# An LSTM layer in 13 sweeps: inputs as pairs of fp16 parts, other load order, h kept as integers, guards at the end

### What does this kernel compute?

```
xW = x @ Wx + b
for t in range(512):
    a = xW[t] + h @ Wh
    i, f, o = sigmoid(a[0:256]), sigmoid(a[256:512]), sigmoid(a[512:768])
    g = tanh(a[768:1024])
    c = f * c + i * g
    h = o * tanh(c)
    out[t] = x[t] + h
```

### What was edited?

- x and Wx are each split into a high and a low fp16 part. Sweep 0 uses high times high only. The other three products are added by fp16 matmuls in sweeps 1 to 4, 7 and 8, for two gates each.
- Both blocks of x are first in their queue. Wx comes as two transfers of 128 whole rows (before: four of 512-byte pieces), one from SyncE's queue and one from ScalarE's, and so does Wh.
- In the 16-bit sweeps h is written as a 16-bit integer, h times 1024, by a scalar_tensor_tensor. Differences of such integers are exact, so S and its additions are gone; the changes of h are fp16 also in the fp32 sweeps, and the change of sweep 0 is a copy.
- The making of the parts of Wx and x, and that of the low part of Wh, stand at other turns of DVE.
- The end: x is added to h on DVE (yT) and no longer by TensorE; the check's error is taken over both blocks at once from what TensorE sums; squares for the guards are made by 32 matmuls after y's, and more input squares by ACT.

The core of the diff:

```diff
+REST = {1: (1, 0, (G, O)), 2: (1, 0, (I, F)), 3: (0, 1, (G, O)), 4: (0, 1, (I, F)), 7: (1, 1, (G, O)), 8: (1, 1, (I, F))}
 ORDER = [G, O, I, F]
 BANK_ENDS = (O, F)
 LOW_FROM = 4
-LOW_FIRST = [4, 5]
+LOW_FIRST = [5, 6]
+LOW_TO = 9
...
+    def pe_rest_of_x(pe, b, m):
+        if m in REST:
+            wx_part, x_part, gs = REST[m]
+            for target in range(C):
+                pe.wait_ge(main.gate_done[b][target], 2 * (m + 1))
+                for g in gs:
+                    for k in range(KD):
+                        nc.tensor.matmul(z_of(b, target, g), gate_w(wx_parts[wx_part], k, g, target),
+                                         x_parts[x_part][b][:, k, :], start=False, stop=True, skip_group_check=True)
...
+    def pe_squares(pe):
+        pe.wait_ge(main.gate_done[1][0], 2 * SWEEPS)
+        late = [[sent(m, c, slice(2 + r * P, 2 + (r + 1) * P)) for c in range(C) for r in range(ROWS)]
+                for m in (SWEEPS - 3, SWEEPS - 2)]
+        wx_blocks = [wx_parts[0][:, k, n * P:(n + 1) * P] for k in range(KD) for n in range(GATES * C)]
+        for n, blocks in enumerate(late + [wx_blocks]):
+            for i, each in enumerate(blocks):
+                mm = nc.tensor.matmul(SQUARES_BANK[:, n * P:(n + 1) * P], each, each, start=n == 0 and i == 0,
+                                      stop=i == len(blocks) - 1, skip_group_check=True)
+        mm.then_inc(squared, 1)
...
+    def pe_y(pe, s, sweeps, b, c):
         pe.wait_ge(s.gate_done[0][b], 2 * sweeps)
+        pe.wait_ge(s.yT_made[b][c], 1)
         for r in range(ROWS_B):
-            nc.tensor.matmul(Y_BANK[b][:, r * HID:(r + 1) * HID], ident[:, :], x_rows[:, b * ROWS_B + r, :],
-                             start=r == 0, stop=False, skip_group_check=True)
-        for c in range(C):
-            pe.wait_ge(s.H_made[b][c], sweeps)
-            for r in range(ROWS_B):
-                at = 2 + (b * ROWS_B + r) * P
-                mm = nc.tensor.matmul(Y_BANK[b][:, r * HID + c * P:r * HID + (c + 1) * P],
-                                      H_of(SWEEPS - 1, c, slice(at, at + P)), half_ident[:, :], start=False, stop=True,
-                                      skip_group_check=True)
+            at = (b * ROWS_B + r) * P
+            mm = nc.tensor.matmul(Y_BANK[b][:, r * HID + c * P:r * HID + (c + 1) * P], yT[c][:, at:at + P],
+                                  half_ident[:, :], start=True, stop=True, skip_group_check=True)
...
+    def act_x_high(act, b):
+        act.wait_ge(xT_made, b + 1)
+        nc.scalar.activation(x_parts[0][b][:, :, :].rearrange("p k t -> p (k t)"), XT_BANK[b],
+                             ACT.Copy, scale=PART_UP).then_inc(x_high_made, 1)
...
-            nc.vector.tensor_tensor(out=H_16[:, m, c, own(b)], in0=gate_of(gates_16, b, c, O),
-                                    in1=tanh_16[c][:, span(b)], op=ALU.mult).then_inc(s.H_made[b][c], 1)
+            nc.vector.scalar_tensor_tensor(out=H_int[:, m, c, own(b)], in0=gate_of(gates_16, b, c, O),
+                                           scalar=H_UP * (FINE if m == CHEAP - 1 else 1.0), in1=tanh_16[c][:, span(b)],
+                                           op0=ALU.mult, op1=ALU.mult).then_inc(s.H_made[b][c], 1)
         else:
-            nc.vector.tensor_tensor(out=H_of(m, c, own(b)), in0=gate_of(gates, b, c, O),
-                                    in1=tanh_cell[c][:, span(b)], op=ALU.mult).then_inc(s.H_made[b][c], 1)
+            nc.vector.scalar_tensor_tensor(out=H_of(m, c, own(b)), in0=gate_of(gates, b, c, O), scalar=H_UP,
+                                           in1=tanh_cell[c][:, span(b)], op0=ALU.mult,
+                                           op1=ALU.mult).then_inc(s.H_made[b][c], 1)
...
+        if m == 0:
+            nc.vector.tensor_copy(sent(m, c, t), H_int[:, m, c, t]).then_inc(done, 1)
+        elif m < CHEAP - 1:
+            nc.vector.tensor_tensor(out=sent(m, c, t), in0=H_int[:, m, c, t], in1=H_int[:, m - 1, c, t],
                                     op=ALU.subtract).then_inc(done, 1)
...
-            dve.wait_ge(S_added[b][c], m - 1)
-            nc.vector.tensor_tensor(out=sent(m, c, t), in0=H_of(m, c, t), in1=S[c][:, t],
-                                    op=ALU.subtract).then_inc(done, 1)
...
-    def dve_S(dve, m, b, c):
-        dve.wait_ge(main.delta_made[b][c], m)
-        if m > 1:
-            dve.wait_ge(S_added[b][c], m - 1)
-        t = own_and_h0(b) if m in (1, CHEAP, CHEAP + 1) else own(b)
-        nc.vector.tensor_tensor(out=S[c][:, t], in0=H_16[:, 0, c, t] if m == 1 else S[c][:, t], in1=sent(m, c, t),
-                                op=ALU.add).then_inc(S_added[b][c], 1)
+    def dve_wx_high(dve, c, k):
+        dve.wait_ge(wx_in[k], 16)
+        columns = [w[:, k, :].rearrange("p (g n) -> p g n", g=GATES)[:, :, c * P:(c + 1) * P] for w in (wx_parts[0], wx)]
+        nc.vector.tensor_scalar(out=columns[0], in0=columns[1], scalar1=PART_UP, scalar2=None,
+                                op0=ALU.mult).then_inc(wx_high_made[c], 1)
+    def dve_wx_low(dve, k):
+        for c in range(C):
+            dve.wait_ge(wx_high_made[c], KD)
+        nc.vector.scalar_tensor_tensor(out=wx_parts[1][:, k, :], in0=wx[:, k, :], scalar=PART_UP,
+                                       in1=wx_parts[0][:, k, :], op0=ALU.mult,
+                                       op1=ALU.subtract).then_inc(wx_low_made, 1)
+    def dve_x_low(dve, b):
+        dve.wait_ge(xT_copied, b + 1)
+        dve.wait_ge(x_high_made, b + 1)
+        nc.vector.scalar_tensor_tensor(out=x_parts[1][b][:, :, :], in0=xT[b][:, :, :], scalar=PART_UP / UP,
+                                       in1=x_parts[0][b][:, :, :], op0=ALU.mult,
+                                       op1=ALU.subtract).then_inc(x_low_made, 1)
+    def dve_wh_round(dve, k):
+        dve.wait_ge(wh_in[k], 16)
+        nc.vector.tensor_scalar(out=wh_round[:, k, :], in0=wh[:, k, :], scalar1=FP16_MOST, scalar2=-FP16_MOST,
+                                op0=ALU.min, op1=ALU.max).then_inc(wh_round_made[k], 1)
...
+    def dve_low_H(dve, b, c):
+        t = own(b)
+        dve.wait_ge(main.H_made[b][c], LOW_FROM + 1)
+        nc.vector.tensor_scalar(out=low_H[:, c, t], in0=H_int[:, LOW_FROM, c, t], scalar1=2.0 / H_UP, scalar2=None,
+                                op0=ALU.mult).then_inc(low_H_made[b][c], 1)
...
+    def dve_yT(dve, s, sweeps, b, c):
+        dve.wait_ge(s.H_made[b][c], sweeps)
+        dve.wait_ge(xT_copied, b + 1)
+        nc.vector.scalar_tensor_tensor(out=yT[c][:, span(b)], in0=xT[b][:, c, :], scalar=2.0 / UP,
+                                       in1=H_of(SWEEPS - 1, c, own(b)), op0=ALU.mult,
+                                       op1=ALU.add).then_inc(s.yT_made[b][c], 1)
+    def dve_error(dve, c):
         for b in range(BLOCKS):
-            dve.wait_ge(S_added[b][c], TRACKED - 1)
-        nc.vector.tensor_tensor(out=S_all[c][:, :], in0=SUM_BANK[c], in1=S[c][:, 2:LEN],
-                                op=ALU.add).then_inc(S_all_made, 1)
-    def dve_error(dve, b, c):
-        dve.wait_ge(main.H_made[b][c], SWEEPS)
-        dve.wait_ge(S_all_made, c + 1)
-        nc.vector.scalar_tensor_tensor(out=error[c][:, span(b)], in0=H_of(SWEEPS - 1, c, own(b)), scalar=0.5,
-                                       in1=S_all[c][:, span(b)], op0=ALU.mult,
-                                       op1=ALU.subtract).then_inc(main.delta_made[b][c], 1)
+            dve.wait_ge(main.H_made[b][c], SWEEPS)
+        dve.wait_ge(sent_summed, c + 1)
+        nc.vector.scalar_tensor_tensor(out=error[c][:, :], in0=H_of(SWEEPS - 1, c, slice(2, LEN)), scalar=0.5 * H_UP,
...
+    def dve_squares(dve):
+        dve.wait_ge(squared, 1)
+        nc.vector.tensor_reduce(squares[:, 0:3], SQUARES_BANK[:, 0:3 * P].rearrange("p (n c) -> p n c", n=3), axis=AX.X,
+                                op=ALU.max).then_inc(squares_found, 1)
+    def dve_squares_weighed(dve):
+        dve.wait_ge(weights_made, 9)
+        dve.wait_ge(inputs_squared, BLOCKS + 4)
+        dve.wait_ge(squares_found, 1)
+        nc.vector.tensor_tensor(out=worst_unit[:, EXTRA:EXTRA + 9], in0=squares[:, :],
+                                in1=squares_weights[:, :], op=ALU.mult).then_inc(main.worst_found, 1)
...
+    def load_wx(eng, k):
+        eng.dma_start(wx[:, k, :], Wx[k * P:(k + 1) * P, :]).then_inc(wx_in[k], 16)
     with es, nc.Block() as block:
         @block.sync
@@ -522,19 +617,10 @@
                 sp.dma_start(x_rows[:, r0:r0 + ROWS_B, :],
                              x[b * W:(b + 1) * W, :].rearrange("(r p) d -> p r d", p=P)).then_inc(x_in[b], 16)
-            def load_wx(c):
-                columns = [Wx.rearrange("(k p) (g n) -> p k g n", p=P, g=GATES)[:, k, :, c * P:(c + 1) * P]
-                           for k in range(KD)]
-                for k in range(KD):
-                    at = wx[:, k, :].rearrange("p (g n) -> p g n", g=GATES)[:, :, c * P:(c + 1) * P]
-                    sp.dma_start(at, columns[k]).then_inc(wx_in[c], 16)
```

(141 more changed lines are left out.)

237 lines of the change are left out of this document (120 added, 117 removed).

### Where does the old version spend its time?

One profiled execution on the slowest core, in us unless ns is written; L12 is line 12 of the kernel. 1 busy time (PEld: TensorE's weight loads), 2 busy tenths in 40 slices (PEclk: granted clock), 3 DMA queues, 4 the chain that ended last, 5 costly groups with the idle time before them and its releaser, 6 DMA issues.

```text
span 124.3 us, 1756 instructions; the slowest of 8 cores (123.6 to 124.3 us)
## 1 busy us (share of the span) xinstructions
PE 86.5 (70%) x560; PEld 61.7 (50%) x560; DVE 98.0 (79%) x262; ACT 88.1 (71%) x192; POOL 4.9 (4%) x24
## 2 busy tenths in 40 slices
PE   5659999976666666888875649657755887996400
PEld 2347868854443444666652425334343676674300
DVE  0610333668999999999999999999999999969920
ACT  4360357887888888888876778766879998967710
POOL 7100430000000000000000000000000000000000
PEclk9999999999999999999999995996899999999965
DMA  3689100000000000000000000000000000000220
GB/s 86 170 243 297 50 0 0 5 0 0 3 0 3 0 0 0 5 0 0 0 0 0 3 5 0 0 0 0 0 0 0 0 0 0 8 3 0 84 84 5
DMA packets 3804, 3.28 MB, mean 26 GB/s; under 512 B 457, under 2 KB 3537, under 8 KB 3794
## 3 DMA queue, kind: packets, MB, share of 16 engines
q1 hardware_dynamic: 3778, 3.15, 8.5%
q10 hardware_dynamic: 16, 0.00, 0.0%
HBM read 2.63 MB, written 0.52 MB: 25 GB/s over the span
## 4 chain that ended last, share of the span: by engine, by line
DVE 43%; PE 23%; ACT 12%; issue 11%; DMA 5%; SPq 1%; DVEq 0%
DVE cell L407 16%; PE Z L743 14%; PE Z L254 7%; DVE product L395 5%; DVE H L420 5%; DMA wx<-Wx 5%; DVE S L451 4%; ACT gates L343 4%; DVE delta L434 3%; DVE H L417 3%; DVE delta L429 3%; ACT gates L337 3%; ACT gates L340 2%; ACT tanh_cell L353 2%; ACT forget L348 1%
## 5 line engine op out<-in xcount | busy, mean ns | idle before, releaser
L254 PE MATMUL Z<-delta,wh_round 128*128 128x256 f16 (+1 forms) x320 | 44.9, 286 | 19.3 <-DVE delta L434 11.8
L254 PEld LDWEIGHTS Z<-delta,wh_round 128*128 128x128 f16 x320 | 29.8, 101 | 32.4 <-DVE delta L434 17.1
L343 ACT ACTIVATE gates<-Z 128x768 f16<-128x768 f32 (+1 forms) x40 | 32.4, 809 | 2.8 <-PE Z L743 2.7
L337 ACT ACTIVATE gates<-Z 128x256 f32<-128x256 f32 (+1 forms) x52 | 19.7, 380 | 6.0 <-PE Z L254 5.8
L395 DVE TENSOR_TENSOR product<-gates 128x256 f16<-128x256 f16 (+1 forms) x40 | 13.6, 340 | 7.3 <-ACT gates L343 5.7
L743 PE MATMUL Z<-xT,wx 128*128 128x256 f32 x64 | 17.2, 432 | 2.5 <-DMA wx<-Wx 2.5
L353 ACT ACTIVATE tanh_cell<-cell 128x256 f32<-128x256 f32 x28 | 11.7, 417 | 8.0 <-DVE cell L407 7.4
L743 PEld LDWEIGHTS Z<-xT,wx 128*128 128x128 f32 x64 | 13.8, 221 | 5.6 <-issue 3.3
L407 DVE TENSOR_TENSOR_SCAN cell<-gates,cell,product 128x256 f32<-128x256 f16 (+1 forms) x20 | 14.9, 745 | 0.0
L407 DVE TENSOR_TENSOR_SCAN cell<-gates,product 128x256 f32<-128x256 f16 (+1 forms) x20 | 13.7, 684 | 0.0
L353 ACT ACTIVATE tanh<-cell 128x256 f16<-128x256 f32 x24 | 10.0, 416 | 3.2 <-DVE cell L407 3.2
(11 more groups left out here) (70 smaller groups left out, 92.0 us busy)
## 6 DMA issues: line engine op xcount, KB each, us to landing
wx<-Wx SPq DMA_DIRECT2D x4, 256.0 KB, 5.8
wh<-Wh SPq DMA_DIRECT2D x2, 512.0 KB, 6.8
x_rows<-x SPq DMA_DIRECT2D x2, 256.0 KB, 4.7
out<-y_rows SPq DMA_DIRECT2D x1, 256.0 KB, 2.6
out<-y_rows SPq DMA_DIRECT2D x2, 128.0 KB, 2.2
b_rows<-b ACTq DMA_DIRECT2D x1, 4.0 KB
h0T<-h SPq DMA_DIRECT2D x1, 1.0 KB, 7.2
b_flat<-b SPq DMA_DIRECT2D x1, 4.0 KB
```

Source lines behind the costliest of these rows:

```text
L254: mm = nc.tensor.matmul(z_of(b, target, g), gate_w(w, k, g, target), moved, start=False, stop=True, skip_group_check=True)
L337: nc.scalar.activation(gate_of(tiles, b, c, G), z_of(b, c, G), ACT.Tanh, scale=DOWN).then_inc(s.gate_done[b][c], 1)
L343: nc.scalar.activation(gate_of(tiles, b, c, I, 3), z_of(b, c, I, 3), ACT.Sigmoid, scale=DOWN).then_inc(s.gate_done[b][c], 1)
```

### How long did it take before?

| what | us |
|---|---|
| median of 3 runs | 126.85 (126.45 to 126.94) |
| the profiled execution | 126.15 |
| its span, slowest core | 124.3 |
| DVE busy | 98.0 (79%) |
| ACT busy | 88.1 (71%) |
| PE busy | 86.5 (70%) |
| scans of sweep 0, units 0 to 3, start at | 16.61, 19.32, 24.53, 27.98 |
| first scan of sweeps 2, 3 and 4 starts at | 35.69, 42.19, 48.68 |
| last h made (starts) | 116.59 |
| last copy of y to its rows; transposing of the worst row | 117.82; 118.52 |
| flag made (starts) | 119.14 |
| GB/s in the first five slices of 3.1 us | 86, 170, 243, 297, 50 |
| mean granted TensorE clock of core 1, as a share of full speed (no time) | 0.951 |

### Did it help?

Faster: a run takes 2.9% less time than it did.

| what | before | after |
|---|---|---|
| median time, us | 126.89 (126.45 to 127.26, 6 runs) | 123.41 (122.54 to 123.75, 6 runs) |
| ratio, 95% interval | | 0.9709 (0.9666 to 0.9751) |
| span of the slowest core, us | 124.3 | 121.8 |
| median span of the cores of each die, us | 124.0 and 123.8 | 120.3 and 120.4 |

A forecast was written before the change was run, and what follows sets the result against it. Taken as bounds: fp32 matmuls until 25.6 us, then DVE, then a tail after the final h. Terms -10.5 +2 -4 +0.5 = -12 took 126.85 to 114.8 us, range 110.8 to 119.5.

The forecast's parts named there:

- the start, "minus 10.5 us": Up to sweep 1: products as 32 fp16 matmuls take 4.2 us, first scan at 12, sweep 1 at 18.5 instead of 29.3.
- The 16-bit sweeps, "plus 2": Sweeps with 16-bit h: S's removal frees DVE, but 7 us of conversions and 16 more matmuls a sweep make plus 2.
- The fp32 sweeps, "minus 4": Later sweeps: four S less take 1.3 us a sweep off DVE, then PE at clock 0.78 binds; minus 4.
- The end, "plus 0.5": Tail after the last h: flag about 6.5 us behind it instead of 2.5, less S_all and error work before; plus 0.5 net.

### Why was the prediction wrong?

**The cause of what was measured.** The change gains because DVE no longer adds to S, the running sum of all the changes sent. With S's 32 additions put back and all else as changed, the ratio to before rose from 0.9709 to 1.0348: 8.1 us, more than the whole gain of 3.5. The rest of the change therefore costs some 4 us net (130.5 us against 126.4 before in that set of runs). In the median of the cores the kernel with S put back reached sweep 1 3.5 us earlier than before and lost 7.7 us in sweeps 1 to 5. Of what is lost, the conversions that make the lower parts of x and Wx cost 2.9 us: without them and the matmuls that use them the kernel took 119.9 us, and without the matmuls alone 123.1. The rest of it was not taken apart by runs. Candidates by the trace are wh_low's two conversions of 1.22 us, before in sweep 0 and now in sweep 3, which took 8.1 us instead of 6.5 and 8.5 without the lower parts; h by scalar_tensor_tensor, 0.42 us instead of 0.29, 24 times; and the longer end.

**The step that failed: the start, "minus 10.5 us".** The prediction had the first scan at 12 us and sweep 1 at 18.5 instead of 29.3. That is 10.8 by its own figures, and the trace of before has 29.42. Measured on the slowest core: first scan 18.06, sweep 1 at 27.18, a gain of 2.2; in the median of the cores 16.2 and 25.4, a gain of 3.6. So 6.9 to 8.3 us of the 8.6 between 114.8 and 123.4 were lost here. Five things were wrong in it:

- x and Wx were to be in by about 9 us, from the bytes that all queues had moved by then. But the transfers of Wh, on two queues too, were in flight with them: on the slowest core x's second block landed at 11.2 us and the last half of Wx at 12.9 (medians: 8.7 and 11.7). With Wh held back until Wx was in, Wx came at 10.6 (10.0). That brought the time to 122.2 us, which is within what the intervals leave open, so this is the smaller part.
- The products were priced at 0.13 us a matmul, as in a later sweep, 4.2 us for 32. They took 7.2 us, 0.21 to 0.23 each, because TensorE was at the lower of its two clock levels until 22.4 us (18.15 on another core), where their distance falls to 0.11. The fp32 products before had begun at 7.64 us, and from 13.1 on they ran at the upper level, 0.22 us apart. What this costs the time was not tested.
- Between landing and first scan the prediction saw only two conversions. The trace has, one after the other on ACT, four bias writes, two copies and two squares of x, and then the gates, beside the first 8 matmuls: 5.2 us from the last landing at 12.9 to the scan at 18.06.
- The first products of Wh were to wait for h0 and GpSimd's chain, until 16.5 us. h0 was in at 14.35 and GpSimd done with it by 16.4, but these products began at 22.08, behind the last product of x and the first conversion of Wh.
- Sweep 0 was to take 6.5 us and took 9.1. Its units are 2 us apart, with conversions of Wh and one of wx_low in DVE's order. With Wh's conversions and the squares of x moved to other places sweep 1 started only 1.2 us earlier in the median of the cores, and the time, 122.8 us, did not change measurably. With Wx in the old order of loading the first scan was 6.3 us earlier and sweep 1 only 0.7, at 123.1 us.

So none of the landings and instructions that were moved holds the start alone; behind each stands another within one or two microseconds. What remains, ACT's pace of 1.6 us a unit (0.38 and 0.81 for the gates, 0.41 for tanh) and TensorE's lower clock level, was read and not tested.

**The 16-bit sweeps, "plus 2".** Sweeps 1 to 5 took 3.7 us more (3.3 in the median of the cores). The direction and the mechanism, DVE's conversions, held; the size was short by 1.7. That conversions and not the added matmuls do it is shown: without the matmuls sweep 2 kept its 7.5 us, without the conversions too it took 6.8. The sweeps were also to shrink to the 5.7 us that DVE would need without S. Sweep 1 did not even without conversions and matmuls: 6.24 us, with DVE busy for 5.87 and ACT for 5.55, so that neither fills it. And 0.6 us of the slowest core's sweep 1 came with a granted clock of 0.78; at 1.00 other cores took 7.08 us instead of 7.72.

**The fp32 sweeps, "minus 4".** Measured -4.05, but for a reason that was half right. S's removal was named. That TensorE at clock 0.78 would then bind did not happen: in sweep 7 the clock stood at 1.00 and DVE was busy 6.58 of 6.60 us. With S back, sweeps 6 to 8 took 7.82 us at clock 1.00, as long as sweep 7 had taken before at 0.78 on one core and at 0.97 on another, so in these sweeps the clock set nothing. Sweep 9 fell from 8.13 to 7.59 us, and S gives 0.2 of that; before, its clock was 0.81 to 0.86 on all cores. Whether the other 0.3 is the clock's stays open.

**The end, "plus 0.5".** Measured +0.7. The flag came 6.0 us behind the last h (6.5 forecast), and the last sweep gave back 2.6 by what it no longer does between its units. Sweeps 10 and 11, for which there was no term, gave 0.6 on the slowest core and 0.1 in the median.

The terms give 2.5 us of span on the slowest core; the median core gained 3.6, near the 3.5 of the time. The slowest core of that execution had its x and Wx latest: first scans lay between 15.5 and 18.1 us over the cores, and between 16.0 and 17.2 before. Behind the start the misses cancel in part, 1.7 too little in the 16-bit sweeps against 0.6 without a term in sweeps 10 and 11, and that is luck.

### What carries over to other kernels?

- Read a start as a chain of landings and of instructions that stand in order on each engine, and list all of them up to the first useful result. Making one large term faster (17 us of fp32 products) brings up the next one, which then has to be priced too. Landings are read per transfer, with all that is in flight, and not from bytes moved.
- Price a matmul at the clock level of the place where it will run. The same fp16 matmul of 256 columns took 0.21 us between starts in sweep 0 and 0.11 in later sweeps.
- An operation on the engine that fills its sweep is worth its distance between starts times its count: 0.33 us removed four times gave 1.2 us in each of sweeps 6 to 8. The engine beside it with slack took 16 more matmuls a sweep for nothing.
- One-off conversions on the engine that fills the sweep, ahead of what the next unit waits for, cost most of what they take: four of 1.22, 1.22, 0.68 and 0.68 us cost 2.9. Moving others (Wh's) to where DVE idled was tried too, and the time did not change measurably.

### What did the runs show of the hardware?

- Both kernels began at TensorE's lower clock level. Before, the distance between fp32 matmuls of 256 columns fell from 0.43 to 0.22 us at 13.1 us, after products from 7.64 on; after the change that between fp16 ones fell from 0.21 to 0.11 at 22.4 us on the slowest core, after products from 13.85 on. Between fp16 matmuls at the lower level and fp32 ones at the upper level there was no difference to speak of.
- More work did not lower TensorE's clock. In sweep 3 the changed kernel had a granted clock of 1.00 with 48 matmul records; without the lower products, at 33 records, it was 0.83 in the same sweep, and in the run without the parts 0.79 and 0.76 in sweeps 3 and 4, after two sweeps with 3.8 and 4.2 us of TensorE work. Over the cores, sweep 3 was below 1.00 on 2 of 8 in the changed kernel and on 7 of 8 in each of these two. The mean over the cores' spans was 0.924 to 0.973 without the matmuls and 0.952 to 0.974 with them. These levels lie between 1.2 and 2.4 GHz, as averages of stretches with both.
- A fall of the clock can cost a sweep 0.2 to 0.7 us. In one execution of the changed kernel sweep 10 took 7.57 us on the four cores with a granted clock of 0.77 there and 6.86 on the two with 1.00, and sweep 1 took 7.27, 7.35 and 7.71 on the three cores with 0.77 or 0.78 and 7.08 on the five with 1.00. In sweep 7 of the kernel before, which DVE filled, it cost nothing: 7.82 us at 0.78 and at 0.97.
- Two queues moved the loads hardly faster than one: 98, 214, 263 and 264 GB/s in the first four slices of 3.05 us, against 86, 170, 243 and 297 before. What changed is the order in which they landed.
- A scalar_tensor_tensor with fp16 operands and 16-bit output takes 0.422 us for 128x256, as with fp32 (0.418), and the subtraction of two 16-bit integers into fp16 0.267, as the fp16 one before.
